# Attention ends of a four-layer gated model: first up product by token tile, head rows normed between norm steps, probability rows one unit ahead

## The diff under test

The first up product (unit 0) of layers 0, 2 and 3 is split by token columns: 336 columns of tiles 0 to 2 first, with the transposes of tile 3 between its two halves, then 112 columns of tile 3. The router's products stand behind all of it (layers 0 and 3) or ahead of its last part (layer 2); before they stood ahead of it, and those of tiles 0 to 2 ahead of tile 3's transposes. On VectorE, the norm rows of tiles 1 and 2 move behind the head norm of the last batch, and the split of tiles 0 to 2 is finished ahead of tile 3's residual. TensorE turns tile 3's head outputs ahead of the norm rows. Tile 3 uses other PSUM columns. The rows of the router's weights are made at unit 2 in place of 3 in layer 0, and at unit 3 in place of 4 in layer 1 (`first` is 3, 4, 0, 1).

```diff
+HS_EARLY = {0: 2, 2: 8, 3: 12}
+ROWS_AT = [2, 3, 0, 1]
...
+                def up_half(c, half, n1, n2):
+
+                    k, i = c % 2, c % 3
+                    for kk in range(KT):
+                        last = three_passes(P[k + 2 * half][:, n1:n2],
+                                            lambda wi, kk: (ring[wi][:, kk, half, 128 * i:128 * i + 128] if l == 0 else
+                                                            wus[c % 4][:, wi, kk, 128 * half:128 * half + 128]),
+                                            lambda xi, kk: hs[:, xi, kk, n1:n2], kk, kk == 0, kk == 1)
+                    return last
...
-                wait_T()
                 if l in ATT:
-                    logits(range(3))
-                    tokens_to_T(2 * l + 1, (3,), 0, 3)
+                    early = 6 * NQ
+                    up_waits(0)
+                    pe.wait_ge(sem("hs_ready"), HS_EARLY[l])
+                    up_half(0, 0, 0, early)
+                    tokens_to_T(2 * l + 1, (3,))
+                    up_half(0, 1, 0, early)
+                    if l == 2:
+                        wait_T()
+                        logits(range(TT)).then_inc(sem("logits"), 1)
+                    pe.wait_ge(sem("hs_ready"), HS_READY[l])
+                    for half in range(2):
+                        up_half(0, half, early, NB * NQ).then_inc(sem("gu_done"), 1)
+                    if l != 2:
+                        wait_T()
+                        logits(range(TT)).then_inc(sem("logits"), 1)
+                else:
                     wait_T()
-                    logits((3,)).then_inc(sem("logits"), 1)
-                else:
                     logits(range(TT)).then_inc(sem("logits"), 1)
-                pe.wait_ge(sem("hs_ready"), HS_READY[l])
+                    pe.wait_ge(sem("hs_ready"), HS_READY[l])
                 for c in range(N + LAG):
-                    if c < N:
+                    if c < N and (c or l not in ATT):
                         up(c)
                     for r in (0, 1) if c == 1 else (c,) if 2 <= c < N else ():
-                        if r == first:
+                        if r == ROWS_AT[l]:
                             probabilities_to_rows()
...
                 if s % 2 and l in ATT:
+                    if l < 3:
+                        outputs_to_cols(l, 3, 4)
                     tokens_to_T(s, range(3))
                     if l < 3:
-                        outputs_to_cols(l, 3, 4)
                         project(l, 3, 4)
                     mixture(l)
...
                     if not more:
-                        norm_tiles(0, 3)
+                        norm_sums(0, 3)
+                        norm_rows(0, 1)
...
             def attention_end(l):
 
+                norm_rows(1, 3)
                 if l:
                     prepare_tile(l, 3)
                 if l < 3:
...
                 transposed(slice(0, 384), P[7][:, 0:384])
                 split_half(0, 6, P[7][:, 0:384])
+                split_lead(HS_LEAD[l] - 1, 0, 6, P[6][:, 0:384])
                 if l < 3:
                     add_outputs(l, 3, 4, 3)
                 signal("sub_done")
-                norm_tiles(3, 4, lambda: split_lead(HS_LEAD[l] - 1, 0, 6, P[6][:, 0:384]))
-                transposed(slice(384, 512), P[1][:, 0:128])
-                split_half(6, 8, P[1][:, 0:128])
-                split_lead(HS_LEAD[l], 6, 8, P[0][:, 0:128])
+                norm_sums(3, 4)
+                norm_rows(3, 4)
+                if l == 2:
+                    transposed(slice(384, 512), P[7][:, 384:512])
+                dve.wait_ge(sem("tr_psum"), n_tr[0] + (l != 2))
+                split_half(6, 8, P[7][:, 384:512])
+                split_lead(HS_LEAD[l], 6, 8, P[6][:, 384:512])
+                if l != 2:
+                    transposed(slice(384, 512), P[7][:, 384:512])
...
-                    if c == first:
+                    if c == ROWS_AT[l]:
                         probability_rows()
                     activate(c)
```

More of the change, by code:

```diff
@@ L637, in outputs_to_cols @@
                     for k in range(KT):
-                        last = nc.tensor.transpose(P[k][:, 128 * t:128 * t + 128], onat[:, t, 128 * k:128 * k + 128], ident[:, :])
+                        dst = P[1][:, 384 * k:384 * k + 128] if t == 3 else P[k][:, 128 * t:128 * t + 128]
+                        last = nc.tensor.transpose(dst, onat[:, t, 128 * k:128 * k + 128], ident[:, :])
                 last.then_inc(sem("o_turned"), 1)
@@ L910, in logits, with up_waits @@
                     return last
-                def up(c):
+                def up_half(c, half, n1, n2):
[6 more added lines that the diff above has]
+                    return last
+                def up_waits(c):
                     m, i = divmod(c, 3)
-                    k = c % 2
                     if l == 0:
@@ L921, in up @@
                         pe.wait_ge(sem("gu_taken"), n0 + c - 1)
+                def up(c):
+                    up_waits(c)
                     for half in range(2):
[L923 to L928, removed]
+                        up_half(c, half, 0, NB * NQ).then_inc(sem("gu_done"), 1)
                 def probabilities_to_rows():
@@ L1609, in _ @@
                     root(sm[:, 1, 3:4], sm[:, 0, 3:4], nr)
-                    transposed(slice(384, 512), P[0][:, 0:128])
-                    nc.scalar.activation(hs[:, 0, 0, 6 * NQ:8 * NQ].rearrange("p (b q) -> p b q", q=NQ), real(P[0][:, 0:128]), ACT.Copy
+                    transposed(slice(384, 512), P[6][:, 384:512])
+                    nc.scalar.activation(hs[:, 0, 0, 6 * NQ:8 * NQ].rearrange("p (b q) -> p b q", q=NQ), real(P[6][:, 384:512]), ACT.Copy
                                          ).then_inc(sem("hs_lead"), 1)
@@ L1663, in transposed, with inverse_root, norm_rows, norm_sums @@
                     V.tensor_scalar(hT[:, 1, cols_], src, scale, None, ALU.mult).then_inc(sem("tr_dve"), 1)
-            def inverse_root(ins, tiles=slice(0, TT), meanwhile=None):
+            def inverse_root(ins, tiles=slice(0, TT)):
                 n_root[0] += 1
                 ins.then_inc(sem("var_ready"), 1)
-                if meanwhile:
-                    meanwhile()
                 dve.wait_ge(sem("std_ready"), n_root[0])
                 step(V.reciprocal(sm[:, 2, tiles], sm[:, 1, tiles]))
-            def norm_tiles(t0, t1, meanwhile=None):
+            def norm_rows(t0, t1):
+                for t in range(t0, t1):
+                    V.tensor_scalar(h[:, t, :], x[:, t, :], mv[:, t, 0:1], sm[:, 2, t:t + 1],
+                                    ALU.subtract, ALU.mult).then_inc(sem("h_ready"), 1)
+            def norm_sums(t0, t1):
                 for t in range(t0, t1):
@@ L1681, in norm_tiles @@
                 step(last)
[L1682 to L1685, removed]
+                inverse_root(V.tensor_scalar(sm[:, 0, t0:t1], mv[:, t0:t1, 1], 1e-5, None, ALU.add), slice(t0, t1))
             def layer_norm(announce, tiles=range(TT)):
@@ L1733, in output_cols @@
                 for k in range(KT):
-                    last = V.tensor_copy(oT[:, k, 128 * t0:128 * t1], P[k][:, 128 * t0:128 * t1])
+                    src = P[1][:, 384 * k:384 * k + 128] if t0 == 3 else P[k][:, 128 * t0:128 * t1]
+                    last = V.tensor_copy(oT[:, k, 128 * t0:128 * t1], src)
                 last.then_inc(sem("o_cols"), 1)
```

## The computation

```python
for l in range(4):
    x = x + tanh(g_xattn[l]) * attention_l(x, ctx)       # 16 heads of 16; 56 queries, 1500 keys
    h = layernorm(x)                                     # per token, over 256 features
    p = route_l(h @ router_l)                            # softmax or sigmoid, top k, normed
    y = sum_e p[:, e] * (silu(h @ gate_e) * (h @ up_e)) @ down_e   # plus shared experts
    x = x + tanh(g_ffn[l]) * y
```

## The kernel as it stood

| what | before |
|---|---|
| median of three runs | 1693.8 us |
| profiled execution, its time | 1692.18 us |
| profiled execution, its span | 1690.4 us |
| TensorE busy | 1556.6 us (92%) |
| VectorE busy | 1118.2 us (66%) |
| ScalarE busy | 945.3 us (56%) |
| GpSimd busy | 501.1 us (30%) |
| granted TensorE clock, whole span | 0.962 |
| granted clock, 383 to 398 us (end of attention 0) | 0.68 |
| granted clock, 1144 to 1161 us (end of attention 2) | 0.74 |
| granted clock, 1622 to 1638 us (end of attention 3) | 0.79 |

### Profiler output for the unedited kernel

How to read it: one execution, slowest core, us unless ns; L and a number is a source line. 1 busy time by engine, 2 the same in 40 slices (tenths; PEclk the granted TensorE clock), 3 DMA queues, 4 the chain that set the end, 5 groups by cost and what they waited for, 6 DMA issues and landing times. The chain is left out here.

```text
span 1690.4 us, 36433 instructions
## 1 busy us (share of the span) xinstructions
PE 1556.6 (92%) x14186; PEld 1291.0 (76%) x14186; DVE 1118.2 (66%) x2637; ACT 945.3 (56%) x1580; POOL 501.1 (30%) x498
## 2 busy tenths in 40 slices
PE   4899999998999888997999999989799999999977
PEld 3688888887985567885878888768578888888865
DVE  6777777766557544556776766766466667666755
ACT  3566666654544443543656656655355566755653
POOL 2222222205548501552222212105442323331012
PEclk9999999998999998998999999998999999999988
DMA  4111111005720203330110111031100111100020
GB/s 159 38 47 43 43 43 43 2 2 161 196 58 19 71 23 124 85 97 32 61 54 22 58 46 54 2 107 31 56 30 27 38 38 38 38 2 2 2 69 27
DMA packets 40481, 88.00 MB, mean 52 GB/s; under 512 B 7720, under 2 KB 28248, under 8 KB 37112
## 3 DMA queue, kind: packets, MB, share of 16 engines
q1 hardware_dynamic: 38120, 78.96, 14.7%
q0 software_dynamic: 2192, 6.72, 1.4%
HBM read 85.20 MB, written 0.46 MB: 51 GB/s over the span
## 5 line engine op out<-in xcount | busy, mean ns | idle before, releaser
L273 POOL TENSOR_TENSOR C<-area,C 128x750 fp32r<-128x750 f32 x96 | 173.1, 1822 | 364.8 <-ACT C L1228 364.8
L1284 ACT ACTIVATE area<-P 125x448 f32<-125x448 f32 x384 | 203.6, 541 | 97.1 <-PE P L737 95.6
L627 PE MATMUL P<-C,ws 128*128 128x500 f32 x864 | 220.7, 405 | 13.2 <-POOL C L273 12.7
L627 PEld LDWEIGHTS P<-C,ws 128*128 128x128 f32 x864 | 161.7, 194 | 49.9 <-issue 20.2
L1829 DVE COPY area<-P 125x448 f32<-125x448 f32 x192 | 119.5, 622 | 95.7 <-PE P L737 95.0
L627 PE MATMUL P<-ws,C 128*125 128x256 f32 x1152 | 145.6, 284 | 3.0 <-DVE flags L1652 1.8
L627 PEld LDWEIGHTS P<-ws,C 128*125 128x125 f32 x1152 | 138.2, 186 | 11.5 <-issue 7.5
L716 PE MATMUL P<-K,Qm 32*112 32x500 f32 x1728 | 138.5, 417 | 7.5 <-DVE v L1778 4.1
L755 PE MATMUL P<-area,v 125*32 125x112 f32 x4608 | 141.5, 263 | 0.7 <-ACT hT L1295 0.7
L755 PEld LDWEIGHTS P<-area,v 125*32 125x32 f32 x4608 | 106.0, 110 | 41.8 <-issue 17.5
L627 PE MATMUL P<-hs,wus_a 128*128 128x448 f32 x444 | 120.5, 393 | 3.1 <-POOL wus_b L321 2.6
(11 more groups left out here) (305 smaller groups left out, 3104.4 us busy)
## 6 DMA issues: line engine op xcount, KB each, us to landing
area<-in_ctxT SPq DMA_DIRECT2D x24, 1500.0 KB, 6.6
wu<-in_up SPq DMA_DIRECT2D x37, 256.0 KB, 2.9
wu<-in_up SPq DMA_DIRECT2D x36, 192.0 KB, 3.1
maskf<-in_mask SPq DMA_DIRECT2D x16, 328.1 KB
wd<-in_down SPq DMA_DIRECT2D x37, 128.0 KB, 2.1
win<-in_wo SPq DMA_DIRECT2D x4, 512.0 KB, 4.3
wd<-in_down SPq DMA_DIRECT2D x18, 96.0 KB, 2.3
maskraw<-in_mask SPq DMA_DIRECT2D x8, 187.5 KB
```

The lines of the kernel that those rows point to most:

```text
L273: nc.gpsimd.tensor_tensor(C[:, 1, o, c0:c0 + NCTX // 2], ctxT[:, o, c0:c0 + NCTX // 2], C[:, 0, o, c0:c0 + NCTX // 2].bitcast(F32), ALU.su ...
L627: ins = nc.tensor.matmul(out, w(wi, k), x(xi, k), start=first and j == 0, stop=last and j == 2)
L1284: nc.scalar.activation(PT[0:CT, p % 2, g, 0:4 * PR], P[TURN[g]][0:CT, 0:4 * PR], ACT.Copy).then_inc(sem("pt_act"), 1)
```

## On the chip

The edit hardly moved the run time (+0.46%).

The changed kernel took 1700.5 us (median of five executions, 1694.15 to 1702.56); the kernel before took 1693.49 us in its five (1691.26 to 1694.01). The ratio is 1.0046, with a 95% interval of 1.0029 to 1.0063: slower by about 0.5%, some 7 to 8 us. The profiled execution is the fastest of the five, 1694.15 us with a span of 1692.0 us, so its trace shows only part of the loss: 2.0 us against the profiled execution of before (1692.18 us).

The account below looks back on a forecast made before the run. VectorE's routing until `pT` was taken to set each attention end. Losses of 1.3 + 0 + 3.5 + 2 us (layers 0 to 3), less 1 to 2 us for the clock, made about 5 us: 1699 us, range 1689 to 1705.

Parts of the forecast that it names:

- The main cause: Attention ends: on VectorE the logits come later by the work put ahead of them, and VectorE's routing sets the end.
- the logits 3 to 4 us later in layers 0, 2 and 3: VectorE, layers 0, 2 and 3: work put ahead of the logits delays them by an estimated 3 to 4 us.
- 3.5 us later in layer 2 and 2 us in layer 3: Attention ends: `pT` comes about 3.5 us later in layer 2 and 2 in layer 3.
- priced at 0.25 us each: TensorE: sixteen router products at 0.25 us, 4 us, stand behind or between unit 0's products, where four stood before.
- a forecast of 1.3, 3.5 and 2: Losses summed for layers 0, 2 and 3: 1.3, 3.5 and 2 us.
- Layer 1, forecast at 0: Layer 1: the 4.21 us wait for `pT` only moves up a unit, for -1 to +1 us, summed as 0.
- TensorE's wait for `pT`: Attention ends: TensorE already waits for `pT` in every layer, so VectorE's routing, some 6 to 16 us, sets the end.
- forecast: 0 to 1: TensorE at the attention ends: done with unit 0 and the router 0 to 1 us sooner.
- The 1 to 2 us for a clock that rises sooner: Whole sum: 1 to 2 us taken off, since steadier TensorE work should raise the clock sooner.
- Tile 3's own norm chain hardly moves: VectorE: tile 3's norm chain stays nearly in place, since the same VectorE work stands ahead of it; no size given.
- The reason forecast for layer 2: Layer 2: transposes of tiles 0 to 2 fall behind the wait for tile 3's quantised output, delaying its projection; unsized.
- a later wait of 2.6 us for GpSimd: Layer 0: of some 4 us lost, this later TensorE wait takes back most, leaving 1.3 us.

## Afterwards

### Why the prediction was right

The forecast was slower, 1699 us with 1689 to 1705 as its range; 1700.5 us was measured.

**The main cause was named, and it is shown.** The change puts the router's products behind most or all of the first up product, so VectorE starts the routing later, and TensorE ends up waiting for the routing's result. With only the router's products, and the copy of tile 3 that feeds them, put back in front, the changed kernel took 1694.71 us, a ratio of 1.0007 (0.9993 to 1.0021) in place of 1.0046 (1.0029 to 1.0063): the loss is gone within the interval. With the router's products alone put late in the kernel before, it took 1708.38 us, a ratio of 1.0094 (1.0075 to 1.0113). Two other parts alone, the probability rows one unit ahead (1.0001) and the new order of norm rows and transposes (1.0006), cost nothing measurable, and the change without the late router and without the earlier rows took 1694.32 us (1.0010, 0.9995 to 1.0024).

**By layer, it is seen in layers 2 and 3; layer 0 stays open.** Each number here is one execution, from the start of the norm's root to a fixed point of the mixture. In layer 2 two traces with the router's products behind most or all of the split first up product took 47.6 and 47.5 us, two with them in front of it 44.6 and 46.0 us, and three with the router and the first up product as before 45.3 to 46.4 us. In layer 3 these are 38.8 and 41.1, 36.2 and 36.2, and 37.5 to 37.9 us. In layer 0 they are 64.4 and 64.3, 67.2 and 65.5, and 62.4 to 63.2 us: all four kernels with the split and early first up product are slower there, and the router in front brought nothing back.

**The delays were over-sized.** The forecast had the logits 3 to 4 us later in layers 0, 2 and 3; in the profiled execution the last router product ends 2.7, 2.2 and 1.8 us later. It had `pT` (the rounded rows of the router's weights) 3.5 us later in layer 2 and 2 us in layer 3; it stands 1.6 and 1.2 us later. One reason can be read: the router's products were priced at 0.25 us each, as at the low clock, 4 us for sixteen. Sixteen took 1.9 us at a granted clock of 1.00; layer 1 of the same trace has the price at 0.50, 3.6 us. Counted to a fixed point of the mixture, layers 0, 2 and 3 lose 1.6, 2.3 and 1.2 us, against a forecast of 1.3, 3.5 and 2. Layer 1, forecast at 0, gains 1.0 us, but in the changed kernel with the probability rows put back to their old unit, where layer 1's code is that of before, it gained 1.9 us: that is no more than executions differ by.

**A wait was misread.** The forecast took TensorE's wait for `pT`, in layers 0, 2 and 3 1.35 us, as a sign that VectorE's routing ends last in every layer. In layers 2 and 3 this wait is 1.35 us in every kernel, however late the routing is: it is the time in which VectorE rounds the rows twice, at 0.61 us each, after TensorE has turned them. What tells of the routing is the wait one step earlier, for the weights `lg`. Before, there was none in layer 2, where the weights stood 0.8 us before TensorE turned them (1154.04 and 1154.86 us), and 1.2 us in layer 3. So some of the delay in layer 2 fell into slack that the forecast didn't count. In the changed kernel TensorE reaches that step 1.3 us sooner after the root in layer 2 and 0.5 us sooner in layer 3 (forecast: 0 to 1), and stands still there for 2.6 us in both.

**The 1 to 2 us for a clock that rises sooner were not there.** Over 387.5 to 398.5 us in layer 0 the granted clock was 0.84 after and 0.53 before, as the forecast had hoped, but it fell again: over 383 to 420 us it was 0.86 in both kernels, over 1130 to 1168 us (layer 2) 0.82 in both, and over 1620 to 1650 us (layer 3) 0.77 in place of 0.83. With the router's products put back in front the same early begin ran at 0.50 from 387.5 to 404.5 us. That the early begin bought nothing (1694.32 us, 1.0010, with router and rows both put back) fits this; no run sets the clock apart from the order. In that kernel layer 3 gained 1.3 us (36.22 in place of 37.56 us), and layer 0 lost 2.7 us (65.46 in place of 62.81).

**The total came close in part by luck.** The four stages make 4.2 us, and the whole profiled execution, the fastest of five, was only 2.0 us above that of before, since the rest of the kernel took less time in it. The other four were 1699.14 to 1702.56 us, and no trace shows where they lose the rest. Terms that were too large and a credit that did not come nearly cancelled in the sum. Two things that differ between executions of the same code are seen in other traces. The layer 3 of the changed kernel and that of the changed kernel with the probability rows put back are the same program, and their stages took 38.77 and 41.14 us: in the second, GpSimd's split overlapped the norm rows, and the granted clock over the 21 us from 1621 us on was 0.76 in place of 0.79 (from 1621.5). That the four executions lost time in this way is possible, but not shown.

**"Tile 3's own norm chain hardly moves" was wrong in layer 3.** Counted from the root, tile 3's norm row starts at 6.28 us in place of 7.72, because two norm rows no longer collide with GpSimd's work. In layer 2 it starts 1.3 us later (13.14 in place of 11.87). The reason forecast for layer 2 is seen: TensorE holds the three normed tiles back until tile 3's quantised output stands, and its wait for that output grew from 3.5 to 6.6 us. How much it costs is not shown: in the kernel of before with the earlier rows alone, whose layer 2 is unchanged, tile 3's root starts 0.9 us later too, and with the new order alone the kernel was no slower.

**The wait for GpSimd in layer 0 gave less back than forecast.** The forecast had a later wait of 2.6 us for GpSimd take back most of some 4 us. `pT` is made with one unit less done, and TensorE waits 2.4 us for it in place of 1.4; the wait for GpSimd fell from 2.6 to 1.8 us, so 0.8 us came back. The stage ended 1.6 us later, near the 1.3 that were forecast; the 4 us were over-sized as well (2.7 us at the last router product).

### What to carry to other kernels

At a boundary between stages, issue first what starts the longest chain on another engine, even where it is small: here 1.9 us of router products open some 9 us of work until `pT` stands (layers 2 and 3), while the up products ahead of them (4.8 us in the kernel with the router late) open work that VectorE takes up only behind the routing. Filling TensorE's idle time gained nothing here, where TensorE then met a wait whose start was pushed back by the same filling. Before a wait is read as the end of a long chain, look one step ahead of it: a wait that stays the same in every kernel is a round trip between two engines. Time the parts of such a change alone and take more than one execution: here the profiled one showed 2 us of a loss of 7.

### What the runs showed of the hardware that was not expected

**A busy TensorE at half its clock for 17 us.** The stretches of layer 0 below are from four kernels. The first three are the kernel before, the changed one, and the changed one with the router's products in front. The fourth is the changed kernel with router and rows both put back, whose code up to there is that of the third. The columns are the stretch, its length, busy time and instructions by engine (TensorE's products first), the granted clock, DMA share and GB/s.

```profile
387.50:398.50 11.00, 9.97 (x36) 8.83 (x36) 8.16 (x34) 4.64 (x9) 1.01 (x1) 0.53 0.23 65
```

```profile
387.50:398.50 11.00, 10.05 (x55) 8.55 (x56) 7.31 (x27) 3.79 (x8) 0.00 (x0) 0.84 0.27 75
```

```profile
387.50:404.50 17.00, 16.84 (x61) 15.67 (x62) 12.42 (x46) 6.97 (x14) 3.05 (x3) 0.50 0.25 66
```

```profile
388.00:399.00 11.00, 9.78 (x50) 9.12 (x51) 8.75 (x35) 5.03 (x10) 0.00 (x0) 0.72 0.28 77
```

In the third TensorE is busy 16.84 of 17 us, and the clock stays at 1.2 GHz, the lower of its two levels, throughout. What it did there was transposes, the projection, router products of 16 columns, and up products of 336, 112 and at last 448 columns. Products of 448 columns came a third of a microsecond apart or more until about 404 us, and 0.2 us apart from then on. In the second, with the same early up products and nearly as large a busy share (10.05 of 11 us), the clock was up for most of the stretch; in the first, with the same busy share as the second (9.97 of 11 us), it was down for most of it. In the fourth, the same products as in the third were granted 0.72, and the last router product ended 11.98 us after the root in place of 13.50. So at a boundary like this the clock follows neither from TensorE's busy share in a stretch nor from the code alone. The Trainium skill ("TensorE: Matmul & The Clock Gate", section "What's actually happening") says that the clock gate is set "based on how busy the PE has been recently"; read as busy time of the profile, the third stretch doesn't agree with it.

**VectorE's norm rows against GpSimd's splits.** Layer 3, kernel before, timeline (VectorE, GpSimd):

```profile
1621.52 3.04 DVE L1684 TENSOR_SCALAR h<-x,mv,sm 128x256 f32<-128x256 f32 x3
...
1621.88 2.54 POOL L306 TENSOR_TENSOR wus_a<-wu,wus_a 128x512 fp32r<-128x512 f32 x2 [56.81 <-ACT wus_a L1395]
```

The same in the changed kernel:

```profile
1622.00 0.41 DVE L1698 TENSOR_SCALAR h<-x,mv,sm 128x256 f32<-128x256 f32 x1
1622.35 1.26 POOL L308 TENSOR_TENSOR wus_a<-wu,wus_a 128x512 fp32r<-128x512 f32 x1 [58.59 <-ACT wus_a L1418]
1623.32 0.76 DVE L1698 TENSOR_SCALAR h<-x,mv,sm 128x256 f32<-128x256 f32 x2
```

A norm row takes 0.41 us by itself. Three of them beside two splits of GpSimd take 3.04 us; with the head norm moved between, two rows fall behind the split and take 0.76 us together. In the kernel with the rows put back, the same two rows met a split and took 1.71 us:

```profile
1621.80 2.54 POOL L308 TENSOR_TENSOR wus_a<-wu,wus_a 128x512 fp32r<-128x512 f32 x2 [58.65 <-ACT wus_a L1418]
...
1622.78 1.71 DVE L1698 TENSOR_SCALAR h<-x,mv,sm 128x256 f32<-128x256 f32 x2
```

So the order on VectorE gained in layer 3 by chance: in the changed kernel GpSimd's second split began late, behind ScalarE's copy, which had waited 1.09 us for the weights' landing (0.65 us in the kernel with the rows put back). The Trainium skill ("SBUF — State Buffer", section "SBUF: two separate sides") says that the port pair which the two engines share is an exclusive lock, held for a whole instruction, which GpSimd contends for with VectorE operations in a two-port mode or with two inputs in SBUF. These rows fit a lock, since the last row ends 0.14 us (before) and 0.15 us (rows put back) behind the second split and is not merely slowed; whether a norm row works in such a mode, no trace shows.
